# Attention over 206,250 edges: the rows by an edge's end are gathered onto those by its source with an accumulating transfer, in place of an addition on DVE

## The chip, the cores and the metric

The kernel runs on one core of one Trainium2 chip. The metric is the device time of one execution in microseconds. The hardware profiler's record of one execution, and three plain runs, are what is known of the kernel before.

## The reference

The reference is a chain of graph layers on 6,250 nodes and 206,250 edges, all in float32: a radial layer, an attention layer, a linear layer, a message layer and a bilinear one. The change touches the attention layer alone. What it computes there, cut to what matters:

```python
msg_s = (s_n @ Ws_src)[src] + (s_n @ Ws_dst)[dst]
msg_v = einsum(v_n, Wv_src)[src] + einsum(v_n, Wv_dst)[dst]
w1 = rbf @ W_rbf
m1_s, m1_v = _cg_tp(msg_s, msg_v, y0, y1, ...)      # products of the message with w1 and the edge's attributes
```

From m1 come scores, a softmax over the edges of each node, and sums of weighted values per node. The two summands of each message are rows of two tables in HBM, table1_src and table1_dst, one row of 224 floats (896 bytes) per node. The change is about how the two rows of an edge are added.

## The kernel before, in words

Each layer is a stage of its own with all five engines, and the stages follow each other with a barrier between them. A table per node is written by a node phase (tab_src and tab_dst by the one ahead of attention); the edges, sorted into blocks by their end, are then walked by an edge phase.

attention_phase (L1568) walks 452 macros of G = 4 tiles of 128 edges, so a macro is 512 edges. Every engine has its own list of steps, and pipeline (L1364) puts them in order: a step with ahead a is run for macro m + a in the turn of macro m. The loop is unrolled U = 4 times; b is the macro modulo 4 and i the turn of the loop. Nothing else sets the order: each engine's queue is as written, and semaphores tie them together.

In the turn of macro m:

- SP (L1633 to L1664) loads the edge records of m + 3 (after pp_done of m - 1, that is when the weighted values of macro m - 1 are made), the edge features (att_row, att_rbf) of m + 2, a part of the records that the next stage wants, and stores the sums of m - 1.
- POOL (L1665 to L1702) runs ends for m + 3: it waits for those records and for msg_done, and issues eight indirect gathers at L1677, by turns one of 128 rows of table1_src and one of table1_dst, for the four tiles. Then send2 issues two or three indirect scatters (L1686) of 32-byte records; they have nothing to do with this stage's own result.
- DVE (L1703 to L1833) runs first_messages for m + 1 (L1754 to L1758: products of the message with what PE put in PSUM at L1921), merge for m - 1 (L1710), last_messages for m + 1 (L1764 to L1773, ends with m1_done), old_max for m (L1717), ends for m + 2 (the comparison L1740, and at L1744 the addition msg = from_src + from_dst, which waits for the eight gathers and ends with msg_done), maxima for m (L1728, one instruction for each of four heads), scale (L1780), activated for m + 1 (L1818, L1823), halves (L1786) and combine for m (L1792 to L1809, ends with pp_done).
- ScalarE copies PSUM to SBUF (L1883 and others) and computes exponentials.
- PE (L1898 to L1993) runs the products of m, spread_scores (L1910; for heads 2 and 3 it also waits for m1_done of m + 1), the transposes turn (L1963), the value matmuls (L1971 to L1979), scores (L1948, L1949), radial for m + 2 (L1921; first_messages waits for it) and sums of m (L1987).

from_src, from_dst and msg have two buffers each; the records have four.

Of the kernel before, what the change touches and what calls it, by code (L numbers as in the profile page):

```python
# [8 lines left out]
I32 = mybir.dt.int32  # L9
# [3 lines left out]
P = 128  # L13
G = 4
S, V = 64, 32
D = S + 3 * V
DX = D + 2 * V
# [24 lines left out]
def after(eng, sem, value):  # L42

    if isinstance(value, int) and value <= 0:
        return
    eng.wait_ge(sem, value)  # L46
# [224 lines left out]
FEAT16, SRC, DST, LOCAL, ATTR, FEAT12, BY = 0, 16, 17, 18, 19, 32, 44  # L271
# [1089 lines left out]
U = 4  # L1361


def pipeline(eng, macros, *stages, depth=U):  # L1364


    def slot(m, i=None):
        for ahead, f in stages:
            if i is not None:
                f((m + ahead) % depth, i + (m + ahead) // depth)  # L1370
            elif 0 <= m + ahead < macros:
                f((m + ahead) % depth, (m + ahead) // depth)

    aheads = [ahead for ahead, _ in stages]
    for m in range(-max(aheads), depth):
        slot(m)
    with eng.Fori(1, macros // depth - 1) as i:
        for m in range(depth):
            slot(m, i)
    for m in range(macros - depth, macros - min(0, min(aheads))):  # L1380
        slot(m)
# [186 lines left out]
def attention_phase(nc, e, edge_macros, macros):  # L1568
# [7 lines left out]
    with ExitStack() as ctx:  # L1576
        def sb(name, shape, dt=FP):
            return ctx.enter_context(nc.sbuf_tensor(f"att_{name}", shape, dt))

        def ps(name, cols=512):  # L1580
            return ctx.enter_context(nc.psum_tensor(f"att_{name}", [P, cols], FP))

        sem = ctx.enter_context(semaphores(nc, "att"))

        rec, rec2 = sb("records", [P, U, G, REC]), sb("records2", [P, U, max(share), REC2 + 1])
        rbf, row = sb("rbf", [80, 2, G * P]), sb("row", [P, 2, G * P])
        ga, gb = sb("from_src", [P, 2, G, DX]), sb("from_dst", [P, 2, G, DX])
        msg, xs = sb("msg", [P, 2, G, DX]), sb("weighted_s", [P, G, S])
        t1, t2, t3 = (sb(f"product{k}", [P, G, 3, V]) for k in range(3))
        dot = sb("dot", [P, G, V])  # L1590
        m1s, m1v = sb("m1_s", [P, G, S + V]), sb("m1_v", [P, G, 3, P])
# [13 lines left out]
        F = ps("front", 2048)  # L1605
        B = [ps(f"back{k}") for k in range(4)]
        rec2_rest = sb("records2_rest", [P, max(rest, 1), REC2 + 1])
        rbf_loaded, row_loaded, gathered, stored = (
            [sem(f"{n}{b}") for b in range(2)] for n in ("rbf_loaded", "row_loaded", "gathered", "stored"))
        rec_loaded, rec2_loaded, rec2_sent = (  # L1610
            [sem(f"{n}{b}") for b in range(U)] for n in ("rec_loaded", "rec2_loaded", "rec2_sent"))
        rest_loaded, rest_sent = sem("rest_loaded"), sem("rest_sent")
        (pool_passed, dve_passed, cmp_done, other_done, eqT_done, msg_done, w1_done, f1_chain, m1_done, T_done, evac, al_done, vv_done,
         gate_done, raw_done, lk_done, tv_done, vst_done, tg_done, vvt_done, spread_done, max_done, old_done, diff_done,
         dd_done, ex_done, fac_done, pk_done, z_copied, back_chain, pp_done, sums_done, merged, start_done) = (
             sem(n) for n in (
                 "pool_passed", "dve_passed", "compared", "other_made", "same_T_made", "msg_made", "w1_made", "front_chain", "m1_made",
                 "m1_turned", "m1_copied", "alpha_val_made", "vv_made", "gate_made", "raw_copied", "leaky_made", "tanh_made",
                 "gated_s_made", "tanh_gate_made", "gated_v_made", "scores_spread", "max_made", "old_max_made",
                 "difference_made", "scores_made", "exps_made", "factor_made", "products_made", "products_copied",  # L1620
# [44 lines left out]
        @block.gpsimd  # L1665
        def _(pool):
            def passed():
                pool.sem_inc(pool_passed, 1)

            def ends(b, i):  # L1670
                m, c, q = U * i + b, b % 2, (U // 2) * i + b // 2
                pool.wait_ge(rec_loaded[b], 16 * (i + 1))
                after(pool, msg_done, m - 1)
                passed()
                for g in range(G):
                    for to, table, col in ((ga, e.tab_src, SRC), (gb, e.tab_dst, DST)):
                        pool.indirect_dma_start(  # L1677
                            out=to[:, c, g, :], out_offset=None, in_=table[:, :],
                            in_offset=bass.IndirectOffsetOnAxis(ap=rec[:, b, g, col:col + 1].bitcast(I32), axis=0))\
                            .then_inc(gathered[c], 16)  # L1680

            def send2(b, i):
                pool.wait_ge(rec2_loaded[b], 16 * (i + 1))
                passed()
                for g in range(share[b]):
                    pool.indirect_dma_start(  # L1686
                        out=e.recs2[:, :], out_offset=bass.IndirectOffsetOnAxis(
                            ap=rec2[:, b, g, REC2:REC2 + 1].bitcast(I32), axis=0),
                        in_=rec2[:, b, g, 0:REC2], in_offset=None).then_inc(rec2_sent[b], 16)

            pipeline(pool, macros, (3, ends), (0, send2), depth=U)
            if rest:
                pool.wait_ge(rest_loaded, 16)
                for g in range(rest):
                    pool.indirect_dma_start(
                        out=e.recs2[:, :], out_offset=bass.IndirectOffsetOnAxis(
                            ap=rec2_rest[:, g, REC2:REC2 + 1].bitcast(I32), axis=0),
                        in_=rec2_rest[:, g, 0:REC2], in_offset=None).then_inc(rest_sent, 16)
                pool.wait_ge(rest_sent, 16 * rest)
            for b in range(U):  # L1700
                pool.wait_ge(rec2_sent[b], 16 * share[b] * (macros // U))

        @block.vector  # L1703
        def _(dve):
# [31 lines left out]
            def ends(b, i):  # L1736
                m, c, q = U * i + b, b % 2, (U // 2) * i + b // 2
                dve.wait_ge(rec_loaded[b], 16 * (i + 1))
                after(dve, sums_done, m - U + 1)
                nc.vector.tensor_tensor(eq[:, b], spread(e.lane[:, :], 1, G), spread(rec[:, b, :, LOCAL], 2, P),  # L1740
                                        ALU.is_equal).then_inc(cmp_done, 1)
                dve.wait_ge(gathered[c], 32 * G * (q + 1))
                after(dve, m1_done, m - 1)
                nc.vector.tensor_tensor(msg[:, c], ga[:, c], gb[:, c], ALU.add).then_inc(msg_done, 1)  # L1744

            def first_messages(b, i):
                m, c, q = U * i + b, b % 2, (U // 2) * i + b // 2
                dve.wait_ge(msg_done, m + 1)
                dve.wait_ge(w1_done, m + 1)
                after(dve, T_done, 4 * m)  # L1750
                w = F[:, :].rearrange("p (g w) -> p g w", g=G)
                vec = msg[:, c, :, S:DX].rearrange("p g (c u) -> p g c u", c=5)
                turned = w[:, :, 2 * S + 4 * V:E1].rearrange("p g (c u) -> p g c u", c=4)
                nc.vector.tensor_tensor(xs[:], w[:, :, S:2 * S], msg[:, c, :, 0:S], ALU.mult)  # L1754
                nc.vector.tensor_tensor(t1[:], w[:, :, 2 * S + V:2 * S + 4 * V].rearrange("p g (c u) -> p g c u", c=3),
                                        vec[:, :, 0:3], ALU.mult).then_inc(f1_chain, 1)
                nc.vector.tensor_tensor(t2[:], turned[:, :, 1:4], vec[:, :, 1:4], ALU.mult)
                nc.vector.tensor_tensor(t3[:], turned[:, :, 0:3], vec[:, :, 2:5], ALU.mult).then_inc(f1_chain, 1)  # L1758

            def last_messages(b, i):  # L1760
                m, c, q = U * i + b, b % 2, (U // 2) * i + b // 2
                w = F[:, :].rearrange("p (g w) -> p g w", g=G)
                vec = msg[:, c, :, S:DX].rearrange("p g (c u) -> p g c u", c=5)
                nc.vector.tensor_tensor(m1s[:, :, 0:S], w[:, :, 0:S], msg[:, c, :, 0:S], ALU.mult)  # L1764
                nc.vector.tensor_tensor(m1v[:, :, :, S:S + V], spread(w[:, :, 2 * S:2 * S + V], 2, 3), vec[:, :, 0:3],
                                        ALU.mult)
                dve.wait_ge(f1_chain, 3 * m + 1)
                nc.vector.tensor_tensor(dot[:], t1[:, :, 0], t1[:, :, 1], ALU.add).then_inc(f1_chain, 1)
                nc.vector.tensor_tensor(m1v[:, :, :, 0:S], spread(xs[:], 2, 3),
                                        spread(rec[:, b, :, ATTR + 1:ATTR + 4], 3, S), ALU.mult)  # L1770
                dve.wait_ge(f1_chain, 3 * m + 3)
                nc.vector.tensor_tensor(m1v[:, :, :, S + V:], t2[:], t3[:], ALU.subtract)
                nc.vector.tensor_tensor(m1s[:, :, S:], dot[:], t1[:, :, 2], ALU.add).then_inc(m1_done, 1)  # L1773
# [356 lines left out]
```

## Time and profile before

| what | value |
|---|---|
| three runs | 23,681.05 to 23,711.75 us, median 23,703.78 us |
| the profiled execution | 23,669.03 us |
| its span in the trace | 23,667.3 us |
| mean granted clock of TensorE | 0.873 of full speed |
| attention stage, from the first addition on | 7,482 to about 16,216 us of the span |

The profiled execution is one more run; its span is what the instructions cover, 1.7 us less than its time. Durations are read from it. The engines are PE (matmuls; PEld is its weight load), DVE, ACT, POOL (which issues the indirect transfers) and SP. An instruction's idle time before it and what ended it stand in brackets or behind an arrow; "issue" is time in which the engine waited for nothing that the profile shows.

### The profile page before, as it was taken

The numbers are of one execution on the slowest core, as the hardware profiler recorded it, in microseconds if no ns is written. First come the engines' busy times: TensorE is split into PE (matmuls) and PEld (weight loads), VectorE is DVE, ScalarE is ACT, GpSimd is POOL, SyncE is SP. The second block draws the span as 40 slices with busy tenths as digits, with TensorE's granted clock in tenths as the row PEclk, the third lists the DMA queues.
The fourth block names the chain that finished last, engine by engine and source line by source line (L and its number), as shares of the span: only waits on it lengthen the run. The fifth ranks groups of instructions, "written<-read, shape, count | busy, mean of one in ns | idle before, by whom it ended". The sixth has DMA issues, their size and how long they took to land. (4 is left out here: it accounts for less than half of the span.)

```text
span 23667.3 us, 289165 instructions
## 1 busy us (share of the span) xinstructions
PE 17660.5 (75%) x71478; PEld 11576.9 (49%) x71478; DVE 16016.9 (68%) x29314; ACT 7149.3 (30%) x22162; POOL 14778.2 (62%) x12485
## 2 busy tenths in 40 slices
PE   3000067777777999999999999997888867777766
PEld 1000044444444555555555555554555555555555
DVE  4400666666655888888888888886555555654777
ACT  0000011111112444444444444443444422222111
POOL 0777545555543777777777777775777757775000
PEclk9999998888876888888888888887999989998666
DMA  4111033333332333333333333333555544444000
GB/s 154 43 51 51 24 91 98 98 98 98 98 85 67 84 82 81 82 81 82 81 82 81 82 81 82 82 82 83 145 144 144 138 118 114 115 114 101 8 8 9
DMA packets 1677627, 2038.34 MB, mean 86 GB/s; under 512 B 738646, under 2 KB 1178186, under 8 KB 1666966
## 3 DMA queue, kind: packets, MB, share of 16 engines
q0 software_dynamic: 550672, 962.87, 17.3%
q1 hardware_dynamic: 1106630, 999.26, 13.5%
q10 hardware_dynamic: 20160, 74.11, 0.8%
q8 instruction: 92, 1.51, 0.0%
q14 instruction: 73, 0.60, 0.0%
HBM read 1376.36 MB, written 658.69 MB: 86 GB/s over the span
## 5 line engine op out<-in xcount | busy, mean ns | idle before, releaser
L1677 POOL DMA_INDIRECT att_from_src<-table_src,att_records x1808 | 2519.4, 1393 | 1265.5 <-DMA att_records<-records 742.8
L1677 POOL DMA_INDIRECT att_from_dst<-table_dst,att_records x1808 | 2834.6, 1568 | 551.0 <-issue 551.0
L1449 POOL DMA_INDIRECT rad_gathered<-table,rad_records x1808 | 1789.9, 990 | 1669.8 <-DMA rad_records<-records 1135.5
L662 PE MATMUL lin_total<-lin_terms,lin_same_node 128*128 128x320 f32 x7232 | 2097.4, 447 | 420.7 <-issue 279.2
L778 PE MATMUL mes_total<-mes_terms,mes_same_node 128*128 128x272 f32 x7232 | 1869.2, 416 | 647.8 <-DVE mes_terms L742 646.0
L715 POOL DMA_INDIRECT mes_terms<-h,mes_records x1808 | 1915.4, 1059 | 609.4 <-issue 521.7
L605 POOL DMA_INDIRECT lin_gathered<-table,lin_records x1808 | 1910.9, 1057 | 607.5 <-issue 508.9
L375 POOL DMA_INDIRECT records<-bucket_records,bucket_place_i x1616 | 1717.9, 1063 | 685.8 <-issue 492.3
L778 PEld LDWEIGHTS mes_total<-mes_terms,mes_same_node 128*128 128x128 f32 x7232 | 1411.3, 200 | 1105.5 <-DVE mes_terms L742 662.1
L662 PEld LDWEIGHTS lin_total<-lin_terms,lin_same_node 128*128 128x128 f32 x7232 | 1381.3, 195 | 1136.7 <-issue 527.6
L1921 PE MATMUL att_front<-w_rbf,att_rbf 80*128 80x384 f32 x3616 | 1906.3, 691 | 18.8 <-DMA att_rbf<-features_ordered 16.8
L1869 ACT COPY att_products<-att_back 128x384 f32<-128x384 f32 x1808 | 870.5, 481 | 3186.3 <-PE att_back L1938 3182.5
L386 PE MATMUL bucket_total<-bucket_ones,bucket_counts 128*49 128x1 f32 x4 | 0.6, 224 | 2238.8 <-DVE bucket_junk L417 2238.8
L1938 PE MATMUL att_back<-value_v,att_gated_v 96*128 96x384 f32 x3616 | 1645.2, 539 | 0.0
L647 ACT ACTIVATE lin_terms<-lin_gathered,lin_records 128x160 f32<-128x160 f32 x3616 | 1201.7, 414 | 1303.7 <-DMA lin_gathered<-table,lin_records 1247.1
L1686 POOL DMA_INDIRECT records<-att_records x1130 | 1338.0, 1184 | 344.5 <-issue 342.9
L1561 PE MATMUL rad_total<-rad_messages,rad_same_node 128*128 128x384 f32 x3616 | 1428.9, 543 | 3.0 <-DVE rad_messages L1500 3.0
L1522 ACT COPY rad_turned<-rad_turned 108x512 f32<-108x512 f32 x452 | 265.0, 586 | 3661.2 <-PE rad_turned L1539 3660.1
L1780 DVE TENSOR_TENSOR att_products<-att_products,att_records 128x2560 f32<-128x2560 f32 x452 | 1274.0, 2819 | 0.0
L763 ACT ACTIVATE mes_terms<-mes_terms,mes_records 128x160 f32<-128x160 f32 x1808 | 625.7, 416 | 1880.3 <-DMA mes_terms<-h,mes_records 1880.3
L622 DVE TENSOR_TENSOR lin_terms<-lin_gathered,lin_records 128x640 f32<-128x640 f32 x904 | 706.6, 823 | 719.2 <-DMA lin_gathered<-table,lin_records 718.3
L1987 PEld LDWEIGHTS att_back<-att_weighted_values,att_same_node 128*128 128x128 f32 x3616 | 1009.9, 326 | 284.6 <-issue 226.7
(318 smaller groups left out, 40998.7 us busy)
## 6 DMA issues: line engine op xcount, KB each, us to landing
sums<-lin_sums SPq DMA_DIRECT2D x452, 320.0 KB
sums<-mes_sums SPq DMA_DIRECT2D x452, 272.0 KB
att_row<-features_ordered SPq DMA_DIRECT2D x452, 256.0 KB
sums<-rad_sums SPq DMA_DIRECT2D x452, 192.0 KB
features_ordered<-rad_turned SPq DMA_DIRECT2D x452, 166.0 KB
att_rbf<-features_ordered SPq DMA_DIRECT2D x452, 160.0 KB
rad_records<-records SPq DMA_DIRECT2D x452, 128.0 KB
att_records<-records SPq DMA_DIRECT2D x452, 128.0 KB
```

The costliest lines, as they stand in the source:

```text
L375: pool.indirect_dma_start(out=e.recs[:, :], out_offset=bass.IndirectOffsetOnAxis(ap=place_i[:, t:t + 1], axis=0), in_=rec[:, b, t - a, :], ...
L605: pool.indirect_dma_start(out=rows_g[:, b, g, :], out_offset=None, in_=e.tab2[:, :], in_offset=bass.IndirectOffsetOnAxis(ap=rec[:, b, g, S ...
L662: last = nc.tensor.matmul(total[b % 2][:, k, 0:HALF], eq[:, b % 2, g, :], terms[:, b % 2, g, 2 * k:2 * k + 2, :].rearrange("p k w -> p (k ...
L715: pool.indirect_dma_start(out=terms[:, b, g, 0:D], out_offset=None, in_=e.h3[:, :], in_offset=bass.IndirectOffsetOnAxis(ap=rec[:, b, g, SR ...
L778: last = nc.tensor.matmul(total[b % 2][:, k, 0:HALF], eq[:, b % 2, g, :], terms[:, b, g, HALF * k:HALF * k + HALF], start=g == 0, stop=g = ...
L1449: pool.indirect_dma_start(out=rows_g[:, b, g, :], out_offset=None, in_=e.tab0[:, :], in_offset=bass.IndirectOffsetOnAxis(ap=rec[:, b, g, S ...
L1561: last = nc.tensor.matmul(total[b % 2][:, 0:AW], eq[:, b % 2, g, :], mid[:, b % 2, g, :], start=g == 0, stop=g == G - 1)
L1677: pool.indirect_dma_start(out=to[:, c, g, :], out_offset=None, in_=table[:, :], in_offset=bass.IndirectOffsetOnAxis(ap=rec[:, b, g, col:co ...
L1686: pool.indirect_dma_start(out=e.recs2[:, :], out_offset=bass.IndirectOffsetOnAxis(ap=rec2[:, b, g, REC2:REC2 + 1].bitcast(I32), axis=0), i ...
L1780: nc.vector.tensor_tensor(zt, zt, spread(rec[:, b, :, BY:BY + 20], 3, V), ALU.mult)\
L1921: last = nc.tensor.matmul(bank(g)[:, 0:E1], rbf[:, c, g * P:(g + 1) * P], e.wrbf[:, :], start=True, stop=True)
L1938: nc.tensor.matmul(o[:, 3 * V:3 * D], vvt[:, c, tile], e.mvv[:, :], start=True, stop=True)\
```

## The change

The buffers from_src and from_dst go, and msg has four buffers in place of two. POOL's step ends is split in two. start_rows, for macro m + 3, gathers the four tiles' rows of table1_src straight into msg[b]; end_rows, for macro m + 2, gathers the rows of table1_dst into the same places with compute_op = add, so that the transfer adds them to what lies there. Its order on POOL in a turn is start_rows, end_rows, send2. The addition on DVE (L1744) and its semaphore msg_done go; first_messages waits for dst_added in its place.

```diff
-        ga, gb = sb("from_src", [P, 2, G, DX]), sb("from_dst", [P, 2, G, DX])
-        msg, xs = sb("msg", [P, 2, G, DX]), sb("weighted_s", [P, G, S])
+        msg, xs = sb("msg", [P, U, G, DX]), sb("weighted_s", [P, G, S])
...
-            def ends(b, i):
-                m, c, q = U * i + b, b % 2, (U // 2) * i + b // 2
+            def start_rows(b, i):
+                m = U * i + b
                 pool.wait_ge(rec_loaded[b], 16 * (i + 1))
-                after(pool, msg_done, m - 1)
+                after(pool, m1_done, m - U + 1)
                 passed()
                 for g in range(G):
-                    for to, table, col in ((ga, e.tab_src, SRC), (gb, e.tab_dst, DST)):
-                        pool.indirect_dma_start(
-                            out=to[:, c, g, :], out_offset=None, in_=table[:, :],
-                            in_offset=bass.IndirectOffsetOnAxis(ap=rec[:, b, g, col:col + 1].bitcast(I32), axis=0))\
-                            .then_inc(gathered[c], 16)
+                    pool.indirect_dma_start(
+                        out=msg[:, b, g, :], out_offset=None, in_=e.tab_src[:, :],
+                        in_offset=bass.IndirectOffsetOnAxis(ap=rec[:, b, g, SRC:SRC + 1].bitcast(I32), axis=0))\
+                        .then_inc(src_gathered[b], 16)
+
+            def end_rows(b, i):
+                pool.wait_ge(src_gathered[b], 16 * G * (i + 1))
+                passed()
+                for g in range(G):
+                    pool.indirect_dma_start(
+                        out=msg[:, b, g, :], out_offset=None, in_=e.tab_dst[:, :],
+                        in_offset=bass.IndirectOffsetOnAxis(ap=rec[:, b, g, DST:DST + 1].bitcast(I32), axis=0),
+                        compute_op=ALU.add).then_inc(dst_added[b], 16)
...
-            pipeline(pool, macros, (3, ends), (0, send2), depth=U)
+            pipeline(pool, macros, (3, start_rows), (2, end_rows), (0, send2), depth=U)
...
                 nc.vector.tensor_tensor(eq[:, b], spread(e.lane[:, :], 1, G), spread(rec[:, b, :, LOCAL], 2, P),
                                         ALU.is_equal).then_inc(cmp_done, 1)
-                dve.wait_ge(gathered[c], 32 * G * (q + 1))
-                after(dve, m1_done, m - 1)
-                nc.vector.tensor_tensor(msg[:, c], ga[:, c], gb[:, c], ALU.add).then_inc(msg_done, 1)
 
             def first_messages(b, i):
                 m, c, q = U * i + b, b % 2, (U // 2) * i + b // 2
-                dve.wait_ge(msg_done, m + 1)
+                dve.wait_ge(dst_added[b], 16 * G * (i + 1))
                 dve.wait_ge(w1_done, m + 1)
```

Where first_messages and last_messages read msg[:, c], they now read msg[:, b].

## Rows read from the trace of the kernel before

**Rows 1.** The page's first part: busy time of each engine over the span.

```profile
PE 17660.5 (75%) x71478; PEld 11576.9 (49%) x71478; DVE 16016.9 (68%) x29314; ACT 7149.3 (30%) x22162; POOL 14778.2 (62%) x12485
```

**Rows 2.** Windows, stage and its middle: us; busy PE, PEld, DVE, ACT, POOL; clock, DMA, GB/s.

```profile
7481.60:16216.00 8734.40, 8614.66 (x37003) 5212.46 (x37004) 7674.32 (x16248) 4282.31 (x14443) 6706.21 (x4754) 0.86 0.31 82
...
9000.00:15000.00 6000.00, 5927.41 (x25365) 3592.71 (x25366) 5262.02 (x11144) 2931.77 (x9897) 4600.08 (x3249) 0.85 0.31 82
```

**Rows 3.** Waits of all engines in the middle 6,000 us: total us, times, longest.

```profile
DVE att_weighted_s L1754 <- PE att_front L1921: 555.0, 310, 2.6
...
POOL att_from_src L1677 <- DMA att_records<-records: 431.2, 183, 3.3
...
PE att_front L1963 <- ACT att_m_T L1883: 71.9, 306, 0.2
...
PEld att_back L1987 <- DVE att_weighted_values L1809: 26.9, 80, 0.5
```

**Rows 4.** Groups by line, middle 6,000 us: the addition on DVE.

```profile
L1744 DVE TENSOR_TENSOR att_msg<-att_from_src,att_from_dst 128x896 f32<-128x896 f32 x309 | 334.3, 1082 | 0.0
```

**Rows 5.** Timeline of PE: start us, us, engine, line, tiles [idle before <-releaser].

```profile
12016.39 1.13 PE L1910 MATMUL att_front<-att_leaky,alpha_dot_spread 32*128 32x512 f32 x4
...
12018.76 1.14 PE L1963 MATMUL att_front<-identity,att_m_v 128*128 128x128 f32 x8 [0.23 <-ACT att_m_T L1883]
...
12034.63 1.13 PE L1910 MATMUL att_front<-att_leaky,alpha_dot_spread 32*128 32x512 f32 x4
```

**Rows 6.** Timeline of DVE, two turns of the loop, columns as above.

```profile
12013.54 0.28 DVE L1773 TENSOR_TENSOR att_m_s<-att_dot,att_product 128x128 f32<-128x128 f32 x1
...
12014.53 1.08 DVE L1744 TENSOR_TENSOR att_msg<-att_from_src,att_from_dst 128x896 f32<-128x896 f32 x1
...
12017.73 0.75 DVE L1728 CUSTOM_DVE_ANT_0 att_masked<-att_front,att_other_node,att_old_max 128x512 f32<-128x512 f32 x1 [0.78 <-PE att_front L1910]
...
12028.32 0.42 DVE L1754 TENSOR_TENSOR att_weighted_s<-att_front,att_msg 128x256 f32<-128x256 f32 x1 [1.25 <-PE att_front L1921]
...
12032.68 0.28 DVE L1773 TENSOR_TENSOR att_m_s<-att_dot,att_product 128x128 f32<-128x128 f32 x1
...
12047.74 0.42 DVE L1754 TENSOR_TENSOR att_weighted_s<-att_front,att_msg 128x256 f32<-128x256 f32 x1 [2.45 <-PE att_front L1921]
```

**Rows 7.** Timeline of POOL, the same two turns.

```profile
12014.27 2.17 POOL L1677 DMA_INDIRECT att_from_dst<-table_dst,att_records  x1 [0.30 <-issue]
...
12020.48 2.57 POOL L1677 DMA_INDIRECT att_from_dst<-table_dst,att_records  x1 [0.30 <-issue]
...
12030.25 0.97 POOL L1677 DMA_INDIRECT att_from_src<-table_src,att_records  x1 [3.26 <-DMA att_records<-records]
...
12033.44 2.15 POOL L1677 DMA_INDIRECT att_from_src<-table_src,att_records  x1 [0.30 <-issue]
...
12044.22 0.95 POOL L1677 DMA_INDIRECT att_from_dst<-table_dst,att_records  x1 [0.30 <-issue]
```

**Rows 8.** By tile or line: duration of one in ns, min/median/max.

```profile
L1677 POOL DMA_INDIRECT att_from_dst<-table_dst,att_records x1808: 942/1008/3292, 7471.4 to 16174.2; - x181
...
L1686 POOL DMA_INDIRECT records<-att_records x1130: 954/974/2684, 7511.9 to 16187.0; - x189
...
L605 POOL DMA_INDIRECT lin_gathered<-table,lin_records x1808: 941/947/1607, 16451.1 to 18932.8; - x181
```

**Rows 9.** Timeline at the stage's start: a gather, and the addition that waits for it.

```profile
7478.95 0.95 POOL L1677 DMA_INDIRECT att_from_dst<-table_dst,att_records  x1 [0.30 <-issue]
...
7481.57 1.09 DVE L1744 TENSOR_TENSOR att_msg<-att_from_src,att_from_dst 128x896 f32<-128x896 f32 x1 [11.39 <-DMA att_from_dst<-table_dst,att_records]
```

**Rows 10.** DMA queues in the attention stage: packets, MB, share of 16 engines.

```profile
q0 software_dynamic: 210334, 419.72, 19.3%
```

**Rows 11.** Windows at each of the two granted clocks, columns as in the second group.

```profile
12005.60:12012.40 6.80, 6.80 (x18) 4.71 (x17) 4.68 (x16) 0.55 (x1) 4.92 (x6) 0.50 0.48 120
12012.40:12026.10 13.70, 13.47 (x69) 7.48 (x68) 12.89 (x25) 9.41 (x32) 11.33 (x8) 1.00 0.24 64
```

More of the change, by code:

```diff
@@ L1607, in attention_phase @@
         rec2_rest = sb("records2_rest", [P, max(rest, 1), REC2 + 1])
[L1608 to L1611, printed above, removed]
+        rbf_loaded, row_loaded, stored = (
+            [sem(f"{n}{b}") for b in range(2)] for n in ("rbf_loaded", "row_loaded", "stored"))
+        rec_loaded, rec2_loaded, rec2_sent, src_gathered, dst_added = (
+            [sem(f"{n}{b}") for b in range(U)]
+            for n in ("rec_loaded", "rec2_loaded", "rec2_sent", "src_gathered", "dst_added"))
         rest_loaded, rest_sent = sem("rest_loaded"), sem("rest_sent")
-        (pool_passed, dve_passed, cmp_done, other_done, eqT_done, msg_done, w1_done, f1_chain, m1_done, T_done, evac, al_done, vv_done,
+        (pool_passed, dve_passed, cmp_done, other_done, eqT_done, w1_done, f1_chain, m1_done, T_done, evac, al_done, vv_done,
          gate_done, raw_done, lk_done, tv_done, vst_done, tg_done, vvt_done, spread_done, max_done, old_done, diff_done,
@@ L1616, in attention_phase @@
              sem(n) for n in (
-                 "pool_passed", "dve_passed", "compared", "other_made", "same_T_made", "msg_made", "w1_made", "front_chain", "m1_made",
+                 "pool_passed", "dve_passed", "compared", "other_made", "same_T_made", "w1_made", "front_chain", "m1_made",
                  "m1_turned", "m1_copied", "alpha_val_made", "vv_made", "gate_made", "raw_copied", "leaky_made", "tanh_made",
@@ L1751, in first_messages @@
                 w = F[:, :].rearrange("p (g w) -> p g w", g=G)
-                vec = msg[:, c, :, S:DX].rearrange("p g (c u) -> p g c u", c=5)
+                vec = msg[:, b, :, S:DX].rearrange("p g (c u) -> p g c u", c=5)
                 turned = w[:, :, 2 * S + 4 * V:E1].rearrange("p g (c u) -> p g c u", c=4)
-                nc.vector.tensor_tensor(xs[:], w[:, :, S:2 * S], msg[:, c, :, 0:S], ALU.mult)
+                nc.vector.tensor_tensor(xs[:], w[:, :, S:2 * S], msg[:, b, :, 0:S], ALU.mult)
                 nc.vector.tensor_tensor(t1[:], w[:, :, 2 * S + V:2 * S + 4 * V].rearrange("p g (c u) -> p g c u", c=3),
@@ L1762, in last_messages @@
                 w = F[:, :].rearrange("p (g w) -> p g w", g=G)
-                vec = msg[:, c, :, S:DX].rearrange("p g (c u) -> p g c u", c=5)
-                nc.vector.tensor_tensor(m1s[:, :, 0:S], w[:, :, 0:S], msg[:, c, :, 0:S], ALU.mult)
+                vec = msg[:, b, :, S:DX].rearrange("p g (c u) -> p g c u", c=5)
+                nc.vector.tensor_tensor(m1s[:, :, 0:S], w[:, :, 0:S], msg[:, b, :, 0:S], ALU.mult)
                 nc.vector.tensor_tensor(m1v[:, :, :, S:S + V], spread(w[:, :, 2 * S:2 * S + V], 2, 3), vec[:, :, 0:3],
```

## The prediction, made before the changed kernel was run

> **What bounds the kernel now.** I read the page first: over the whole span PE is the busiest engine (75%), DVE has 68% and POOL 62% [rows 1]. These are averages over many stages, and the edit touches one, so the second view is the busy time of the attention stage by itself. It lasts 8,734 us, and PE is busy 8,615 of them; DVE has 88% of it and POOL 77% [rows 2]. The third view, the waits in the middle 6,000 us, says the same from the other side: PE's matmuls waited 71.9 us in all, every time for ScalarE's copy at L1883, and never for DVE; DVE waited 555 us for PE's radial matmuls (L1921) before each first_messages [rows 3]. The addition ran 309 times in that stretch [rows 4], so one turn of the loop (a macro of 512 edges) is 6,000 / 309.5 = 19.39 us, with PE idle 0.23 of it. **PE bounds the stage**, and the turns are 452.
>
> POOL is the second thing to look at. In the same stretch it is busy 4,600 us [rows 2] and waits 431 us for the records' load [rows 3]; the other 969 us are the 0.30 us between two issues [rows 7]. Per turn that is 14.86 busy, 3.13 between issues and **1.39 free**. POOL is thus only 7% behind PE, and this is the number that the change must live within.
>
> 0.2% of this kernel, about what a measurement can tell from no change, is 47 us, or 0.10 us per turn.
>
> **The change, part by part.**
>
> *The addition goes.* 452 x 1.082 us = 489 us leave DVE [rows 4]. Nothing of it lies on the path. After the addition DVE takes the maxima of heads 0 and 1 and then, in one of the two turns shown, sits 0.78 us before L1728 until PE has spread heads 2 and 3 [rows 6]; the start of the next first_messages is set by PE in both turns (1.25 and 2.45 us of waiting) [rows 6]. So the 1.08 us come back as a longer wait for PE. What DVE could still hand over earlier is the weighted values before L1987, where the weight load waited 26.9 us in 6,000 [rows 3]: at most 26.9 x 8,734 / 6,000 = 39 us, and no matmul waits there. I count 0.
>
> *POOL gets time back.* A gather that runs alone takes 0.95 us (minimum 942 ns) [rows 8]; the one beside the addition takes 2.17 us, and its like in the next turn 2.15 us [rows 7]. The first starts at 12014.27 and the addition at 12014.53 [rows 6]. Of its excess of 1.22 us, up to 0.34 belongs to the comparison (L1740) that runs just ahead of the addition, so 0.88 us per turn is the addition's. POOL's free time becomes 1.39 + 0.88 = 2.27 us. The Trainium skill (SBUF — State Buffer, Who interferes with whom) agrees that a DVE instruction with two SBUF inputs contends with GpSimd's reads, but infers that tensor_tensor does not hold up descriptor generation, which wants the write side. By that inference the 0.88 would be 0, and POOL would still end at 19.2 us against 19.39 in the sum below. The row decides here: 2.17 us is measured.
>
> *Four plain gathers become accumulating ones.* The number of transfers stays 8 a turn. The trace has no accumulating transfer, so its time on POOL is bounded. Below: nothing extra, 0.95 us as it is; no gain, as it needs all that a plain gather needs. Above: a second row stream (the old contents of msg) is to be described for each of the 128 rows, at most as much as a whole second gather, +0.95 us. Which end is nearer? A gather of 896-byte rows, one of 640-byte rows and a scatter of 32-byte rows all have minima of 942, 941 and 954 ns [rows 8]: the price goes by transfers of 128 rows and not by bytes. One more stream out of what are already two sides suggests half of 0.95 at worst and a third as likely; I take +0.30 us, so 1.25 us alone, 4 x 0.30 = 1.20 us per turn.
>
> *One more wait and one more increment on POOL.* The wait on src_gathered of macro m+2 stands behind the four source gathers of m+3. Those of m+2 were issued a turn (19.4 us) earlier, so it never blocks; I give both 0.10 us. Behind it in POOL's queue are the four accumulating gathers, then the scatters (L1686) and the next turn's gathers. The wait on msg_done goes and cost nothing: the trace puts all of POOL's waiting on the records. SP's queue is not touched.
>
> POOL's sum per turn: 17.99 - 0.88 + 1.20 + 0.10 = **18.41 us against PE's 19.39**. Still 0.98 free.
>
> *The rows are needed a turn earlier.* This is the hidden part of the edit. Before, the eight gathers of one turn were for macro m+3 and were added long after. Now the last four are for m+2, and first_messages(m+2) opens the very next turn. The eighth transfer sits at the same place in POOL's queue, so its end can be read now: 12020.48 + 2.57 = 12023.05, and 12044.22 + 0.95 = 12045.17 [rows 7]. At the stage's start, with DVE idle, a gather's end (7479.90) is 1.67 us before the addition that waits for it [rows 9]; I take that as the landing. Landed: 12024.72 and 12046.84, against first_messages at 12028.32 and 12047.74 [rows 6]. Room: 3.60 and **0.90 us**. The relief adds 0.88, the dearer instructions take 1.20, and the landing itself grows: the queue's 4,766 transfers held each of the 16 engines for 19.3% of 8,750 us [rows 10], 0.35 us each, and reading the old row as well may double that, +0.35 (bounds 0 and, for read, add and write one after the other, 0.70). Room in the tight turn: 0.90 + 0.88 - 1.20 - 0.35 = 0.23 us. Even a miss is covered: from the end of DVE's m1_s to the PE instruction that needs it pass 12016.39 - 12013.82 = 2.57 us, and 12034.63 - 12032.96 = 1.67 us [rows 5, 6]. So a lateness of up to 1.67 us costs PE nothing. If this cover were gone, each us late would be up to a us per turn.
>
> *Stage start.* The first accumulating gathers stand behind the source gathers of two macros: about 4 x 1.25 us later than now, +5 us once.
>
> **Sum.** 0 x 452 + 5 = +5 us. The profiled execution took 23,669 us, the median of the runs is 23,704, 0.15% above it; from the median: **23,709 us, no change that can be measured.**
>
> **Rivals.**
>
> 1. *POOL becomes the bound: slower.* The place is POOL's queue, the price the extra c per accumulating gather, the turn 17.99 - 0.88 + 0.10 + 4c = 17.21 + 4c, and it decides from c = 0.55 us (an instruction of 1.50 us). At c = 0.95 the turn is 21.01 us, +1.62 x 452 = +732 us: 24,436. For it: only 7% of room, and an operation nobody timed here. Against it: the flat 0.95 us over all sizes.
>
> 2. *The sums land late: slower.* If the transfer itself is slow, first_messages waits with a free POOL. Room in the tight turn is 0.90 + 0.88 - 1.20 + 1.67 = 2.25 us of extra landing. With 5 us extra the tight turns lose 2.75 us, the others (room 5.85) nothing: 226 x 2.75 = +622 us at most, about half of it if the delayed turns eat DVE's later waits: 24,020. For it: the Trainium skill (DMA: Bandwidth & Descriptors, Rules for kernel authors) says that an accumulate reads its destination and writes it later. Against it: the engines are idle 69% of the stage [rows 2].
>
> 3. *PE's clock settles otherwise: faster.* The granted clock alternates: 6.8 us at half (1.2 GHz), 13.7 us at full (2.4 GHz), and before it fell PE had been busy 13.5 of 13.7 us, so no pause brings the fall about [rows 11]. The stage's mean of 0.86 means 28% of it at half, 2,450 us. If other timing on DVE shortened this by a tenth, PE would win back half of 245 us: 23,580. Nothing in the edit acts on PE's order, so this is a small chance, and it could go the other way too.
>
> **Chances.** Forecast 0.53; rival 1 0.27; rival 2 0.10; rival 3 0.10. Faster by over 0.2%: 0.10. Within: 0.53. Slower: 0.37. The range goes from 23,640 (the 39 us of the weight loads, and part of rival 3) to 24,440 (rival 1 at its upper bound). The forecast's own range is 23,665 to 23,755.
>
> **What would show it.** Right: L1744's group gone; PE's wait still ScalarE's 72 us in 6,000; DVE waiting longer before L1728 and first_messages; accumulating gathers with a minimum near 1.25 us; no 2.2 us gather where the addition was; POOL still waiting for the records. Wrong by rival 1: POOL's wait for records near 0 and its instructions without a gap. By rival 2: first_messages waiting for the DMA into att_msg while POOL waits for records. A turn other than 19.4 us with PE unbroken means the clock.

## The result, and the profile after

The changed kernel takes 24,110.9 us (median of four runs, 24,036.9 to 24,145.5) against 23,694.6 us: ratio 1.0171, 95% interval 1.0145 to 1.0197. It is **slower by 416 us**. The profiled execution took 24,092.7 us.

The waits of the middle 6,000 us, the same stretch as in [rows 3] (engine, line that waited, releaser: us, times, longest):

```profile
DVE att_weighted_s L1759 <- DMA att_msg<-table_dst,att_records: 535.2, 143, 6.5
POOL att_msg L1676 <- DMA att_records<-records: 482.3, 149, 9.2
...
DVE att_masked L1736 <- PE att_front L1915: 347.4, 248, 3.5
...
DVE att_weighted_s L1759 <- PE att_front L1926: 250.8, 154, 2.8
...
PE att_back L1915 <- DVE att_sums L1718: 204.1, 91, 5.2
...
PE att_front L1968 <- ACT att_m_T L1888: 59.0, 251, 0.2
```

L1759 is the old L1754, the first product of first_messages; L1915 is the old L1910. There are 297 turns in this stretch now, 20.20 us each against 19.39. Two rows are new. In 143 turns first_messages waited for the sums to land, 3.7 us in the mean and 6.5 at most. PE stood 91 times before L1915 because of DVE's L1718, the merge: 204 us. The wait for ScalarE's copy is, per turn, nearly what it was (0.20 us against 0.23). The windows, stage and its middle, with the columns of [rows 2]:

```profile
7481.60:16650.00 9168.40, 8717.50 (x37056) 5190.46 (x37056) 7220.56 (x15819) 4303.10 (x14465) 7017.80 (x4766) 0.85 0.39 78
9000.00:15000.00 6000.00, 5736.34 (x24360) 3422.15 (x24360) 4744.84 (x10395) 2826.06 (x9504) 4612.60 (x3120) 0.85 0.39 78
```

PE's idle time per turn is (204.1 + 59.0) / 297 = 0.89 us against 0.23: 0.65 of the 0.81 us that a turn got longer. The other 0.16 is PE's busy time, 5,736 / 297 = 19.31 us for the same matmuls against 5,927 / 309.5 = 19.15; why the same matmuls take longer is left open. Over 452 turns 0.81 us would be 366 us. Read over the whole stage, the first and the last first_messages start 9,117.8 us apart where it had been 8,714.3. That is 404 of the 424 us by which the two profiled executions differ; 6 more go at the stage's start and 14 behind it.

What POOL does. The two kinds of gather by line in the middle 6,000 us (mean of one in ns behind the busy time):

```profile
L1685 POOL DMA_INDIRECT att_msg<-table_dst,att_records x1188 | 2491.4, 2097 | 362.0 <-issue 362.0
L1676 POOL DMA_INDIRECT att_msg<-table_src,att_records x1188 | 1231.9, 1037 | 798.9 <-DMA att_records<-records 482.3 <-issue 316.6
```

By tile, the whole stage (min/median/max in ns; last, the us from issue to landing):

```profile
L1676 POOL DMA_INDIRECT att_msg<-table_src,att_records x1808: 942/974/1763, 7469.7 to 16572.2; - x181
L1685 POOL DMA_INDIRECT att_msg<-table_dst,att_records x1808: 1531/1657/4219, 7479.7 to 16594.2; - x181
...
DMA to landing us min/median/max: 3.5/4.3/6.8
```

The queue of these transfers in the 6,000 us (packets, MB, share of 16 engines):

```profile
q0 software_dynamic: 251876, 275.75, 27.5%
```

An accumulating gather alone takes 1.53 us where a plain one takes 0.94. **The extra is 0.59 us**, twice what was put in. The queue moved as many bytes per turn as before, but in 83% more packets (251,876 in 297 turns against 143,493 in 309.5, so 96 more for each accumulating transfer), and held the engines for 27.5% of the time where it had been 19.1%. POOL itself is not full: it still waits 482 us for the records.

Now one late turn of the changed kernel, engine by engine. The timeline of POOL:

```profile
12000.26 3.91 POOL L1685 DMA_INDIRECT att_msg<-table_dst,att_records  x1 [0.30 <-issue]
12004.47 2.27 POOL L1685 DMA_INDIRECT att_msg<-table_dst,att_records  x1 [0.30 <-issue]
12007.05 1.66 POOL L1685 DMA_INDIRECT att_msg<-table_dst,att_records  x1 [0.30 <-issue]
...
12036.62 0.97 POOL L1676 DMA_INDIRECT att_msg<-table_src,att_records  x1 [8.50 <-DMA att_records<-records]
```

The timeline of DVE:

```profile
11999.92 2.81 DVE L1785 TENSOR_TENSOR att_products<-att_products,att_records 128x2560 f32<-128x2560 f32 x1
...
12003.85 1.48 DVE L1791 TENSOR_TENSOR att_half_sums<-att_products 128x1280 f32<-128x1280 f32 x1
...
12006.82 0.69 DVE L1814 TENSOR_TENSOR att_weighted_values<-att_values,att_exps 128x128 f32<-128x128 f32 x3
12013.09 0.42 DVE L1759 TENSOR_TENSOR att_weighted_s<-att_front,att_msg 128x256 f32<-128x256 f32 x1 [5.58 <-DMA att_msg<-table_dst,att_records]
...
12014.83 0.31 DVE L1718 TENSOR_TENSOR att_sums<-att_scaled_old,att_back 128x164 f32<-128x164 f32 x1
...
12033.63 0.43 DVE L1759 TENSOR_TENSOR att_weighted_s<-att_front,att_msg 128x256 f32<-128x256 f32 x1 [0.29 <-PE att_front L1926]
```

The timeline of PE:

```profile
12013.12 0.84 PE L1943 MATMUL att_back<-value_v,att_gated_v 96*128 96x384 f32 x2
12015.28 1.57 PE L1915 MATMUL att_back<-att_leaky,alpha_dot_spread 32*128 32x512 f32 x4 [1.32 <-DVE att_sums L1718]
```

The timeline of SP:

```profile
12007.69 0.33 SPq L1637 DMA_DIRECT2D att_records<-records  x1
12008.23 0.33 SPq L1643 DMA_DIRECT2D att_row<-features_ordered  x1
```

Read it in order of time. The second accumulating gather starts at 12000.26 beside DVE's largest instruction and takes 3.91 us; the third, beside L1791 and what follows, 2.27; so the fourth starts at 12007.05, when DVE has nearly finished the turn (its last product starts at 12006.82), and ends at 12008.71. Its packets are on the queue when SP loads the records, att_row and att_rbf (544 KB in all). The sums have landed at 12013.09, 4.38 us after the instruction's end. DVE waited 5.58 us, its merge ran at 12014.83, and PE, through with L1943 a little before, stood 1.32 us before L1915. One turn later first_messages is held by PE for 0.29 us only and by nothing else. And as the records of a turn are loaded at the end of the one before, POOL then sits 8.50 us idle before its next gather.

The late turn shown is one of two kinds. Of the 143 late turns 142 lie whole in this stretch. The fourth gather ended behind DVE's last product 80 times, by 1.2 us in the median, and its sums then landed 3.1 to 5.3 us after its end, 4.2 in the median. The other 62 times it ended ahead of that, and the landing was 2.2 to 3.0 us, 2.3 in the median. Such a turn is late too, as a landing of 2.3 us needs the gather to end 2.3 us before first_messages could start.

### The profile page after: what moved, and what is told of

The parts are those of the page before. It is cut to its first block and busy times, and to the rows that moved or that the text cites. A ratio compares the mean times of both kernels' runs of the same rounds, so it can differ in the third digit from the quotient of the medians.

```text
span 24091.0 us, 288604 instructions
## 1 busy us (share of the span) xinstructions
PE 17747.9 (74%) x71478; PEld 11545.1 (48%) x71478; DVE 15548.1 (65%) x28862; ACT 7165.3 (30%) x22162; POOL 15089.3 (63%) x12485
## 5 line engine op out<-in xcount | busy, mean ns | idle before, releaser
L1685 POOL DMA_INDIRECT att_msg<-table_dst,att_records x1808 | 3765.9, 2083 | 550.9 <-issue 550.6
L1676 POOL DMA_INDIRECT att_msg<-table_src,att_records x1808 | 1868.6, 1034 | 1384.4 <-DMA att_records<-records 901.3
L1926 PE MATMUL att_front<-w_rbf,att_rbf 80*128 80x384 f32 x3616 | 1778.7, 651 | 18.6 <-DMA att_rbf<-features_ordered 16.5
L1943 PE MATMUL att_back<-value_v,att_gated_v 96*128 96x384 f32 x3616 | 1696.1, 554 | 0.0
L1888 ACT COPY att_m_T<-att_front 128x512 f32<-128x512 f32 (+1 forms) x1808 | 980.8, 585 | 605.6 <-PE att_front L1968 603.3
```

The lines of the kernel that those rows point to most:

```text
L1676: pool.indirect_dma_start(out=msg[:, b, g, :], out_offset=None, in_=e.tab_src[:, :], in_offset=bass.IndirectOffsetOnAxis(ap=rec[:, b, g, S ...
L1685: pool.indirect_dma_start(out=msg[:, b, g, :], out_offset=None, in_=e.tab_dst[:, :], in_offset=bass.IndirectOffsetOnAxis(ap=rec[:, b, g, D ...
L1926: last = nc.tensor.matmul(bank(g)[:, 0:E1], rbf[:, c, g * P:(g + 1) * P], e.wrbf[:, :], start=True, stop=True)
L1943: nc.tensor.matmul(o[:, 3 * V:3 * D], vvt[:, c, tile], e.mvv[:, :], start=True, stop=True)\
```

## The experiments

Three theories stood at the start: the sums land late because POOL's instructions are dearer and stand behind the source gathers (1), POOL's queue as a whole is the bound (2), the packets load the DMA engines (3). Ratios are to the kernel before, run beside each, with 95% intervals.

### The accumulating gathers first (a1_ends_first)

```diff
-            pipeline(pool, macros, (3, start_rows), (2, end_rows), (0, send2), depth=U)
+            pipeline(pool, macros, (2, end_rows), (3, start_rows), (0, send2), depth=U)
```

> The change with one line swapped: in each turn POOL runs end_rows (the accumulating gathers of m+2) ahead of start_rows (the source gathers of m+3) and ahead of the wait for the records. Theory 1 (the sums land too late for first_messages): the sums land some 5 us earlier, DVE no longer waits for att_msg, PE no longer waits for the merge, the turn is 19.4 us again: 23,640 to 23,760 us. Theory 2 (POOL's queue as a whole is too long): POOL's work per turn is the same, so 24,050 to 24,150 us. Theory 3 (the accumulating transfers load the DMA engines): unchanged too, 24,050 to 24,150 us.

Measured: 23,763 us, 1.0028 (1.0017 to 1.0040). Its waits:

```profile
DVE att_weighted_s L1759 <- DMA att_msg<-table_dst,att_records: 86.2, 35, 5.8
...
PE att_back L1915 <- DVE att_sums L1718: 13.7, 7, 4.7
```

Five sixths of the loss are gone with all the accumulating left in. The late turns are 35 instead of 143, and PE waits for the merge 13.7 us instead of 204. So theory 2 falls as the main cause, and theory 3 with it, as the queue still holds the engines for 28.4% of the time; the order, that is the lead, carries the loss. Freed of the wait for the records, POOL's instructions and the gaps between them now fill (4,886 + 3,243 x 0.30) / 6,000 = 98% of the stretch, by the window row

```profile
9000.00:15000.00 6000.00, 5915.14 (x25299) 3582.96 (x25298) 4945.23 (x10806) 2926.49 (x9879) 4886.27 (x3243) 0.85 0.40 81
```

so there is nothing left in it to catch up with.

### No accumulation, same order (a2_plain_second)

```diff
-                        compute_op=ALU.add).then_inc(dst_added[b], 16)
+                        .then_inc(dst_added[b], 16)
```

> The change without compute_op: the gathers by an edge's end overwrite the rows by its source instead of being added to them, so the message lacks its first summand; order, waits and bytes are those of the change. Theory 1a (the price of the accumulating instruction, 1.53 us for 0.94, is what makes the sums late): the fourth gather ends where it did before, with 1 us or more to spare: 23,650 to 23,760 us. Theory 1b (the shortened lead alone makes them late): DVE still waits for att_msg in the tight turns, 23,900 us or more. Theory 2 (POOL's total): 23,700, as in 1a.

Measured: 23,707 us, 1.0004 (0.9994 to 1.0013). The gather by line (min/median/max in ns):

```profile
L1685 POOL DMA_INDIRECT att_msg<-table_dst,att_records x1808: 942/946/3614, 7480.4 to 16209.9; - x181
```

The waits in the middle 6,000 us:

```profile
POOL att_msg L1676 <- DMA att_records<-records: 753.0, 259, 4.5
DVE att_weighted_s L1759 <- PE att_front L1926: 541.1, 309, 2.6
```

The same line, order and buffers with compute_op taken away is back at 942 ns, so the 0.59 us belong to the accumulating itself. The shortened lead alone costs nothing: no turn in the 6,000 us waits for the rows. And POOL's free time, 431 us in 6,000 before, is 753: the addition had held it up by (753 - 431) / 309.5 = 1.04 us per turn (the prediction took 0.88).

### The addition alone (a3_before_no_add)

```diff
...
-                nc.vector.tensor_tensor(msg[:, c], ga[:, c], gb[:, c], ALU.add).then_inc(msg_done, 1)
...
```

> The kernel before without the addition on DVE: both rows are gathered as before (into four buffers each), the products read the rows by source alone, so the message lacks its second summand. It prices the 1.08 us per turn alone. PE as the bound: 23,640 to 23,730 us, the 489 us come back as longer waits for PE. DVE as the bound: about 23,210 us.

Measured: 23,711 us, 1.0009 (0.9999 to 1.0018). 489 us of DVE's work are worth nothing. Where they went:

```profile
DVE att_weighted_s L1751 <- PE att_front L1918: 538.1, 309, 2.6
...
DVE att_masked L1728 <- PE att_front L1907: 362.9, 309, 1.5
```

DVE waits 363 us for PE's spread scores where it had waited 93: 0.87 us more per turn. POOL's wait for the records is 755 us, as in the run before.

### Less traffic beside it (a4_short_row)

```diff
+                n = G * P if isinstance(m, int) else 16
-                sp.dma_start(row[:, c, :], ...)
+                sp.dma_start(row[:, c, 0:n], ...)
```

> The change with the 256 KB load of att_row cut to 8 KB after the first two macros, so the masks are made from stale values; waits and instructions are as in the change. If the late sums are late because their packets queue behind this load at the turn's start, the landing shortens and the time falls by half of the loss or more: below 23,900 us. If the lateness is POOL's own (instructions that are longer and start later), the time stays within 0.3% of the change: 24,040 to 24,180 us.

Measured: 23,832 us, 1.0060 (1.0044 to 1.0075). Two thirds of the loss are gone, at an unchanged price on POOL. The late turns are not fewer but shorter:

```profile
DVE att_weighted_s L1760 <- DMA att_msg<-table_dst,att_records: 646.2, 189, 5.3
...
PE att_back L1916 <- DVE att_sums L1719: 25.9, 77, 1.1
```

The longest wait is 5.3 us in place of 6.5, and PE waits 26 us for the merge. Where the fourth gather ended behind DVE's turn, as it did 119 times, its sums landed 3.2 us after its end in the median, against 4.2. It seemed to say that the loads at the turn's start are what makes a small lateness large. Two runs put that to the test without leaving anything out.

### SP's loads moved (b1_turned_first, c1_row_on_act)

The first has SP issue att_row and att_rbf ahead of the records; the second has ScalarE issue att_row as soon as it has used the buffer.

```diff
-            pipeline(sp, macros, (3, load), (2, load_turned), (1, load2), (-1, store), depth=U)
+            pipeline(sp, macros, (2, load_turned), (3, load), (1, load2), (-1, store), depth=U)
```

> The change with SP's steps in another order: load_turned (att_row and att_rbf, 416 KB) ahead of load, so it no longer stands behind the wait for pp_done and starts before the turn's end. Nothing is left out. Theory C (in the late turns the last accumulating gather's packets meet these loads right at the turn's start, which makes a small lateness a large one): the loads are moved ahead of it, and a good part of the loss goes, 23,780 to 23,980 us. If the lateness is POOL's alone, the time stays 24,040 to 24,180 us.

Measured: 24,332 us, 1.0269 (1.0253 to 1.0285): worse, where a gain was expected. The timelines of SP, POOL and DVE in one turn of this run, and below them the waits:

```profile
12009.09 0.33 SPq L1643 DMA_DIRECT2D att_row<-features_ordered  x1
...
12010.60 0.33 SPq L1637 DMA_DIRECT2D att_records<-records  x1
```

```profile
12011.93 1.53 POOL L1685 DMA_INDIRECT att_msg<-table_dst,att_records  x1 [0.31 <-issue]
```

```profile
12015.76 0.42 DVE L1759 TENSOR_TENSOR att_weighted_s<-att_front,att_msg 128x256 f32<-128x256 f32 x1 [5.34 <-DMA att_msg<-table_dst,att_records]
```

```profile
DVE att_weighted_s L1759 <- DMA att_msg<-table_dst,att_records: 929.5, 217, 6.3
...
PE att_back L1915 <- DVE att_sums L1718: 347.9, 156, 5.3
```

DVE ended this turn at 12010.42. So att_row did start earlier, 1.33 us ahead of the turn's end where it had been 0.72 behind it (12008.23 against 12007.51 in the turn shown above), and the records are issued 0.18 us after the end as before; but now 416 KB stand ahead of them. POOL's source gathers wait for the records, the accumulating ones stand behind these, 217 turns are late and PE waits 348 us for the merge. In the turn shown the landing itself is short, 12015.76 - 12013.46 = 2.30 us, but the fourth gather ended 3.04 us behind DVE. A miss of the theory, but one that shows the lead at work: it begins with the records.

```diff
...
+                if not isinstance(m, int) or m + 2 < macros:
+                    act.dma_start(row[:, c, :], e.ft[bass.ds((m + 2) * FT + (FT - 1), 1), :].broadcast_to([P, G * P]))\
+                        .then_inc(row_loaded[c], 16)
```

> The change with the 256 KB load of att_row issued by ScalarE, right after it has used the buffer, in place of SP's queue at the turn's start. Nothing is left out. Theory C (the late sums are made later by what is loaded at the turn's start): the time falls as in the run with the short row, which was 23,832 us: 23,780 to 23,900 us. If the short row's gain came from the bytes that it left out and not from where they ran: 24,000 us or more.

Measured: 24,172 us, 1.0216 (1.0197 to 1.0234). The second miss, and the plainer one:

```profile
DVE att_weighted_s L1759 <- DMA att_msg<-table_dst,att_records: 926.7, 245, 6.0
...
PE att_back L1918 <- DVE att_sums L1718: 216.1, 144, 5.0
```

Moved out of the turn's start, the 256 KB meet the accumulating transfers elsewhere: DVE waits for sums in 245 turns. In both runs the landing after a gather that ends behind DVE's turn is shorter, 3.3 us (b1) and 3.5 (c1) in the median against 4.2 in the change, but after one that ends ahead of it longer, 4.1 and 3.7 against 2.3. So the short row's gain came from bytes that were not moved, and not from where they ran. That the other traffic lengthens the landing is shown; a better place for it was not found.

### Both orders together, and the control (b2_both_orders, b3_before_turned_first)

> end_rows ahead of start_rows on POOL, and load_turned ahead of load on SP. Theory: with the accumulating gathers first, 35 of 309 turns still waited for the sums; without the loads at the turn's start these land sooner: 23,700 to 23,770 us, no faster than the kernel before, as PE sets 19.4 us. If POOL, filled to 98% in that order, is what costs the last 70 us, it stays at 23,740 to 23,790 us.

Measured: 23,731 us, 1.0013 (1.0004 to 1.0022), with all the accumulating in. The late turns are 22 and PE waits 10 us for the merge:

```profile
DVE att_weighted_s L1759 <- DMA att_msg<-table_dst,att_records: 76.5, 22, 3.8
...
PE att_back L1915 <- DVE att_sums L1718: 9.7, 5, 2.7
```

> The control: the kernel before with load_turned ahead of load on SP. No engine waits for these loads in the trace of before, so 23,670 to 23,720 us. A gain here would mean that the order on SP is worth something by itself and has to be taken off from the two runs above.

Measured: 23,691 us, 0.9998 (0.9989 to 1.0007). SP's order is worth nothing by itself, and whether it helps beside a1's order is not settled, as the intervals of the two runs overlap. No version in which all four second gathers accumulate beat the kernel before.

### Two accumulating gathers of four (b4_two_of_four)

```diff
-                        compute_op=ALU.add).then_inc(dst_added[b], 16)
+                        **({"compute_op": ALU.add} if g < 2 else {})).then_inc(dst_added[b], 16)
```

> The change with compute_op on two of the four gathers of end_rows; the other two overwrite, so half the messages lack their first summand. POOL's extra is 2 x 0.59 = 1.18 us per turn in place of 2.36. Theory D (a threshold: the loss starts once the fourth gather no longer ends before the turn does): room in the tight turn 0.90 + 0.88 - 1.18 = 0.60 us, so 23,680 to 23,780 us. If the loss went in proportion to the number of accumulating gathers: half of 417 us, about 23,900 us.

Measured: 23,713 us, 1.0006 (0.9997 to 1.0015). Its waits have one row for the sums, and none of PE for the merge:

```profile
DVE att_weighted_s L1759 <- DMA att_msg<-table_dst,att_records: 24.9, 9, 3.4
```

Half the accumulating costs nothing that can be told from noise, all of it 1.71%. It is a threshold: in this run the fourth gather always ended before DVE's turn did, and its price was hidden.

### Late rows without any accumulation (c3_plain_late)

The plain gathers of a2, with POOL's order start_rows, send2, end_rows.

> No accumulating transfer at all: the change without compute_op (the message lacks its first summand), and with POOL's order start_rows, send2, end_rows, so that the second gathers end 2.6 to 3.9 us later. POOL's work per turn is that of the kernel before. Theory 1 (only lateness costs): the fourth gather ends 1 to 2 us after the turn's end in most turns, DVE waits for att_msg, and the time is at least that of the change, 24,100 to 24,600 us. If the accumulating itself were the cause, 23,700 us.

Measured: 24,590 us, 1.0380 (1.0352 to 1.0408), more than twice the loss of the change, without one accumulating transfer and with less work on POOL.

```profile
POOL att_msg L1676 <- DMA att_records<-records: 1577.9, 197, 14.7
DVE att_weighted_s L1759 <- DMA att_msg<-table_dst,att_records: 804.5, 147, 8.2
...
PE att_back L1915 <- DVE att_sums L1718: 500.7, 131, 7.3
```

The same two rows as in the changed kernel, larger: 805 us of waiting for rows, 501 us of PE waiting for the merge. POOL meanwhile waits 1,578 us. Rows of plain gathers land later beside the loads too: 3.6 us after the end of a fourth gather that ended behind DVE's turn, 2.0 us otherwise (medians of the late turns). So late rows are enough to bring the whole loss, without any accumulating; and the accumulating with little lateness cost 0.3% (a1).

### The merge ahead of first_messages (c2_merge_first, c4_before_merge_first)

```diff
-            pipeline(dve, macros, (1, first_messages), (-1, merge), (1, last_messages), (0, old_max), (2, ends),
+            pipeline(dve, macros, (-1, merge), (1, first_messages), (1, last_messages), (0, old_max), (2, ends),
```

> The change with DVE's merge ahead of first_messages instead of behind it. Theory M (a late first_messages costs PE time because the merge stands behind it in DVE's queue, and PE's L1915 needs the merge): PE's wait for att_sums, 204 us in 6,000, goes to near 0, and the time falls below 24,000 us; in the turns that are not late, first_messages now waits some 2 us for the sums of PE, which the room before heads 2 and 3 should just cover. If PE waits for m1_s instead, the time stays at 24,050 us or rises.

Measured, on the change: 23,831 us, 1.0068 (1.0051 to 1.0085).

```profile
DVE att_sums L1718 <- PE att_back L1992: 1104.3, 305, 4.4
...
PE att_front L1915 <- DVE att_m_s L1778: 46.9, 85, 4.2
...
DVE att_weighted_s L1759 <- DMA att_msg<-table_dst,att_records: 26.5, 10, 4.2
```

The window of the middle 6,000 us:

```profile
9000.00:15000.00 6000.00, 5875.20 (x25024) 3537.76 (x25023) 4844.17 (x10680) 2893.47 (x9766) 4771.12 (x3204) 0.85 0.41 80
```

PE's matmuls no longer wait for att_sums at all, and 60% of the loss is gone. What is left is, among others, the wait for m1_s before heads 2 and 3 (47 us on PE). That the waits for sums fell from 143 to 10 is partly bookkeeping: DVE now stands before the merge first.

> The control for the merge ahead of first_messages, on the kernel before: what the edit costs where no sum is late. PE's room of 1.67 us before heads 2 and 3 against some 2.2 us that first_messages starts later: 0 to 0.5 us in the tight turns, 23,700 to 23,830 us.

Measured, on the kernel before: 23,613 us, 0.9974 (0.9963 to 0.9984). **Faster than the kernel before**, where a small cost was expected. The first row is the window from 7,481.6 to 16,100 us, over which the kernel before had a clock of 0.86; then waits of the middle 6,000:

```profile
7481.60:16100.00 8618.40, 8209.03 (x36716) 4793.87 (x36714) 7558.74 (x16120) 4251.54 (x14335) 6549.49 (x4717) 0.92 0.32 82
```

```profile
DVE att_sums L1710 <- PE att_back L1987: 716.4, 312, 4.0
...
PE att_front L1971 <- DVE att_max L1728: 75.4, 230, 0.4
...
PE att_back L1987 <- DVE att_weighted_values L1809: 70.3, 115, 0.7
```

PE now does wait for DVE in the stage, 75 us before L1971 and 70 before L1987 where it had been none, and yet the stage is shorter: its granted clock is 0.92 where [rows 2] have 0.86, and PE is busy 5,722 us of the middle 6,000 instead of 5,927, for 312 turns instead of 309.5.

## Why the prediction was wrong, point by point

The likeliest case was no change; the kernel became slower by 416 us, in the way of rival 2, with a price of rival 1's kind. The range reached up to 24,440 us for rival 1, whose mechanism did not happen, so it is in part luck that the time lies inside it.

- **PE bounds the stage, and the addition is worth nothing**: right. Without it the time moves by 0.09%, within the interval (a3), and DVE's time comes back as waits for PE, 0.87 us per turn before L1728 alone.
- **POOL gets time back**: right, 1.04 us against 0.88. Here the row had been set against the Trainium skill (SBUF — State Buffer, Who interferes with whom), whose inference that tensor_tensor does not hold up descriptor generation would have given 0. The measurement decides against the inference. A slip beside it: without the relief POOL's sum would be 18.41 + 0.88 = 19.29 us, not 19.2; it changes nothing.
- **The accumulating instruction, +0.30 us: the step that failed first.** It is +0.59. The flat price by rows was read from plain transfers only, and from it half of the upper bound was called the worst; 0.59 is more than half. Each such transfer also put 96 packets more on the queue for the same bytes; whether these are what takes POOL's time is not shown. The upper bound, 0.95, held.
- **POOL's sum stays under PE's**: right as a statement, by other terms. With 0.59 it would be 17.21 + 2.36 = 19.57 us, over PE's 19.39; measured is 4,613 / 297 busy and 3.0 of gaps, 18.5 us, with 482 us of waiting left. The gathers of source rows fell from 1.39 to 1.04 us in the mean, which the sum did not foresee. Rival 1 in its own form did not happen.
- **The rows are needed a turn earlier**: the mechanism was right, the room was not. Redone with what was measured: 0.90 + 1.04 - 2.36 - 0.45 (the landing; at the stage's start first_messages begins at 7488.93, 2.12 us after its last gather's end at 7486.81, against 1.67; the prediction took 0.35) = -0.87 us in the tight turn, where it had 0.23. With two accumulating gathers it is 0.90 + 1.04 - 1.18 - 0.45 = +0.31, and that run lost nothing.
- **"A lateness of up to 1.67 us costs PE nothing": the step that failed second.** The first thing on PE that waits for DVE behind first_messages is not heads 2 and 3 but the merge, before L1910. In the two turns read before, the merge ended at 12011.29 and 12030.44 and L1910 began at 12013.39 and 12031.64: the room was 2.10 and 1.20 us, and in the tight turn behind them, from 12050.31 to 12051.57, 1.26 us. The edit gave first_messages a new wait, ahead of the merge in DVE's queue, and the prediction followed only first_messages' own products. Put ahead of it, the merge gave back 1.03% of 1.71. The same edit gained 0.26% on the kernel before (c4), but there with a granted clock of 0.92, which c2 did not have (0.85); if that gain is taken off nevertheless, 0.77% remain.
- **A small lateness stays small**: not asked, and false. When the fourth instruction slips past DVE's last SBUF work of a turn, it meets the loads of the next turn, and the sums land 4.2 us after its end in the median, against 2.3 otherwise. The records' load, and with it POOL's next start, hang on DVE's end of turn, so a late turn makes POOL late again. Two thirds of the time lost depended on 248 KB of other traffic per turn (a4); where that traffic had better run is open, as two tries failed.
- **Rival 2's price**, 24,020 us, was 91 us short; its room of 5.85 us in the other turns should read 3.60 + 0.88 - 1.20 + 1.67 = 4.95, so that with 5 us extra they lose 0.05 us and not nothing; its place and its releaser rows were as foretold ("first_messages waiting for the DMA into att_msg while POOL waits for records"). Its share of 0.10 was too small against 0.27 for rival 1: by the prediction's own terms the sums were late in the tight turn from an extra of (0.90 + 0.88 - 0.35) / 4 = 0.36 us per gather, while POOL was full only from 0.55. Only the cover of 1.67 us, the step that failed second, stood between such a lateness and a loss.
- **The clock** (rival 3) did not change with the edit, 0.85 in the middle 6,000 us as before. It did with another one (c4).

## What to carry to other kernels

When an operation is moved to an engine with free time, count its lead as well as its work: here the work fitted and the lead did not, and the same transfers issued first in the turn cost 0.3% instead of 1.7%. After a wait is added, look down the waiting engine's queue for everything that others need, not only for what the wait guards. And an unknown price between two bounds should be tested against the smallest room on its way; if the room is filled before the middle of the bounds, the likeliest case is the far side.

## What was not expected of the hardware

An accumulating gather of 128 rows of 896 bytes takes POOL 1.53 us against 0.94 for a plain one, and puts 96 packets more on the queue. Beside the loads of a turn's start its sums land 4.2 us after the instruction's end, and 2.3 us away from them (medians). A DVE addition with two SBUF operands (1.08 us) held up POOL's gathers by 1.04 us per turn. And in one run short pauses of PE went with a higher granted clock: with 278 us of PE idle in 6,000 in place of 73, the attention stage had 0.92 of full speed instead of 0.86 and got shorter, 0.26% of the kernel. The total of the pauses does not explain it. The changed kernel's PE was idle for 6,000 - 5,736 = 264 us, by waits of up to 5.2 us for the merge, and its clock stayed at 0.85; in c4 no wait of PE for another engine was longer than 0.7 us. PE's own work at the two levels is in [rows 11]; that short pauses caused the clock is argued from this one edit and not shown. The merge moved ahead together with the accumulating gathers first was not run.
